# Transformer layer on one core: an interleaved prologue, maxima rows placed by ScalarE, two pairs of score banks in the last batch, and half of the gate and up weights split in the second stage

**Trace summary.** One profiled execution on the slowest core, in us unless ns is written; L12 is line 12 of the kernel. 1 busy time (PEld: TensorE's weight loads), 2 busy tenths in 40 slices (PEclk: granted clock), 3 DMA queues, 4 the chain that ended last, 5 costly groups with the idle time before them and its releaser, 6 DMA issues. The chain is left out here.

```text
span 804.2 us, 13930 instructions
## 1 busy us (share of the span) xinstructions
PE 699.6 (87%) x5328; PEld 515.1 (64%) x5328; DVE 560.9 (70%) x817; ACT 407.0 (51%) x574; POOL 308.1 (38%) x314
## 2 busy tenths in 40 slices
PE   4577487799998999997987996979999999999984
PEld 3455254365665656664654455768888988889884
DVE  5577345466776767678664463379899898998985
ACT  3632056467574766767565652444545354453522
POOL 5136357448574694842132421020404214041230
PEclk9796589799999999999899999799999999999996
DMA  4003916637367373736510501211021020210101
GB/s 139 1 4 123 147 24 163 104 98 173 105 175 139 96 199 104 201 86 172 129 53 5 213 24 66 65 53 27 7 73 52 26 78 0 78 35 19 52 1 53
DMA packets 48592, 67.62 MB, mean 84 GB/s; under 512 B 6232, under 2 KB 27224, under 8 KB 48536
## 3 DMA queue, kind: packets, MB, share of 16 engines
q1 hardware_dynamic: 48436, 66.74, 31.7%
q10 hardware_dynamic: 100, 0.13, 0.1%
HBM read 43.12 MB, written 23.07 MB: 82 GB/s over the span
## 5 line engine op out<-in xcount | busy, mean ns | idle before, releaser
L684 DVE TENSOR_REDUCE bmax<-mx_ps 128x8 f32<-128x1024 f32 (+1 forms) x150 | 183.5, 1223 | 127.0 <-PE mx_ps L918 126.5
L585 ACT ACTIVATE prob<-ex_ps 128x1024 f32<-128x1024 f32 x160 | 163.7, 1023 | 95.8 <-PE ex_ps L946 93.4
L450 POOL TENSOR_SCALAR_AFFINE_SELECT prob<-prob 128x512 f32<-128x512 f32 x128 | 81.7, 652 | 164.0 <-ACT prob L585 163.6
L1167 POOL TENSOR_TENSOR hm_l<-v_sb,hm_h 128x2048 fp32r<-128x2048 f32 x8 | 38.0, 4746 | 211.8 <-ACT hm_h L1221 211.8
L1444 PE MATMUL u_ps<-x1h,w_up_parts 128*128 128x512 f32 x256 | 91.3, 397 | 4.1 <-DVE v_sb L1293 4.1
L1444 PE MATMUL g_ps<-x1h,w_gate_parts 128*128 128x512 f32 x256 | 91.8, 399 | 1.4 <-DVE x1l L1284 1.4
L963 PE MATMUL pv_ps<-prob,v_sb 128*32 128x512 f32 (+3 forms) x1024 | 88.1, 465 | 0.0
L1207 ACT ACTIVATE qk_raw<-g_ps 128x512 f32<-128x512 f32 x64 | 37.8, 592 | 92.2 <-PE g_ps L1444 92.0
L903 PE MATMUL mx_ps<-mask_b,half_id 64*128 64x128 bf16 (+1 forms) x600 | 47.9, 240 | 26.2 <-DVE bmax L684 23.9
L903 PEld LDWEIGHTS mx_ps<-mask_b,half_id 64*128 64x128 bf16 x600 | 17.4, 95 | 78.4 <-DVE bmax L684 59.6
L1488 PE MATMUL d_ps<-wd_h,hm_h 128*128 128x256 f32 x224 | 63.3, 283 | 0.9 <-DVE hm_l L1361 0.4
(11 more groups left out here) (172 smaller groups left out, 1601.2 us busy)
## 6 DMA issues: line engine op xcount, KB each, us to landing
y_sb<-x SPq DMA_DIRECT2D x12, 512.0 KB, 4.3
xT_sb<-xT SPq DMA_DIRECT2D x8, 512.0 KB, 3.7
q_st<-q_parts SPq DMA_DIRECT2D x32, 128.0 KB, 4.0
k_st<-k_parts SPq DMA_DIRECT2D x32, 128.0 KB, 4.4
x<-y_sb SPq DMA_DIRECT2D x8, 512.0 KB, 3.1
xh<-x SPq DMA_DIRECT2D x8, 512.0 KB, 3.8
q_parts<-part_h SPq DMA_DIRECT2D x14, 256.0 KB
q_parts<-part_l SPq DMA_DIRECT2D x14, 256.0 KB
```

The costliest lines, as they stand in the source:

```text
L450: nc.gpsimd.affine_select(out=block, in_=block, compare_op=ALU.is_ge, fill=0.0, base=0, pattern=[[0, n], [1, P]], channel_multiplier=-1).t ...
L585: nc.scalar.activation(out, ex_ps[:], ACT.Exp).then_inc(ex_act, 1)
L684: nc.vector.tensor_reduce(out=out, in_=src, axis=AX.X, op=ALU.max).then_inc(mx_read, 1)
L1167: nc.gpsimd.tensor_tensor(hm_l[par][:, 0:4, :], h[0][:], hm_h[par][:, 0:4, :].bitcast(f32), ALU.subtract).then_inc(hm_ls[0], 1)
```

**Old kernel.**

| | us |
|---|---|
| median of 3 runs | 812.5 (811.11 to 817.47) |
| the profiled execution, device time | 805.91 |
| its span, first to last instruction | 804.2 |
| PE busy in the span | 699.6 (87%) |
| DVE busy | 560.9 (70%) |
| ACT busy | 407.0 (51%) |
| POOL busy | 308.1 (38%) |
| mean granted TensorE clock | 0.937 of full |

**Computes.**

```python
q, k, v = (x @ W.T for W in (Wq, Wk, Wv))     # 16 heads of 16; q and k get rotary embedding
attn = softmax(causal(q @ k.T / 4))           # per head, 512 x 512
x = layernorm(x + (attn @ v) @ Wo.T)
h = silu(x @ w_gate) * (x @ w_up)             # 256 -> 1024
h = keep the 2 largest of every 4 by magnitude
x = layernorm(x + h @ w_down)                 # 1024 -> 256
```

**Patch.**

- **Prologue.** Ahead of it stand 40 matmuls on `mask_b` that nobody reads (`WARM_UP`). Its list is written anew: R, QK and fills of batch 0 alternate, `repeat_heads(0)` stands ahead of the last tile's projection, batch 1's projections come earlier, its transposes T stand between the fills 8 and 12 instead of behind fill 14, and the first five fills of batch 1 and all four projections of batch 2 join the list. The five fills, as those of batch 0, use `mx_ps` and `ex_ps` in turn. POOL's `split_low(1)` waits until DVE has rotated batch 0, and POOL rotates batch 2 ahead of the loop. R's high parts get four buffers in `aT_h` and `aT_l`, so that `part_h` is free for T. ACT starts the spills of batch 1's high parts, SP those of the low parts. The ones rows are placed (`place_ones`) at nm instead of behind the last R. The loop begins at slot 0.
- **Batch 2** loses its own slots (`AT_2`, `ROPE_2_AT`, `QUARTER_2`) and takes those of the others.
- **Maxima's rows.** nm stands at slot -5 instead of -4. ACT instead of SP starts the DMAs, two a batch instead of four: the high row in slot -4, the low one in slot -3 behind `low_nm`.
- **Last batch.** Its score steps go to `ex_ps` and `mx_ps` in turn, and step n waits for exp n-2 instead of n-1. The 2 matmuls a slot are gone; the 24 behind the last slot stay.
- **Weights.** DVE splits only half a = 0 of gate and up in slots 5 to 8; half a = 1 (4 times a cast and a subtraction) is done in the second stage, behind `low_down` and ahead of the first `product`. `project` waits for the parts at k = 0 and k = 4.

The diff, cut:

```diff
-    ... ("nm", 0, -4) ...
+    ... ("nm", 0, -5) ...
-PROLOGUE = (
-    [("QK", 0, t) for t in range(4)] + [("R", 0, i) for i in range(8)] + [("QK", 1, 0), ("QK", 1, 1)]
-    + [("F", 0, f) for f in range(5)] + [("R", 0, i) for i in range(8, 12)]
-    + [("V", 0, 0), ("V", 0, 1), ("QK", 1, 2)] + [("F", 0, f) for f in range(5, 10)]
-    + [("R", 0, i) for i in range(12, 16)] + [("V", 0, 2), ("V", 0, 3), ("QK", 1, 3)]
-    + [("F", 0, f) for f in range(10, 15)] + [("T", 1, i) for i in range(4)] + [("F", 0, f) for f in range(15, 20)]
-    + [("QK", 2, 0), ("nm", 0, 0), ("QK", 2, 1)]
-)
+FIRST_FILLS = 5
+PROLOGUE = [
+    ("QK", 0, 0), ("QK", 0, 1), ("QK", 0, 2), ("QK", 0, 3), ("R", 0, 0), ("R", 0, 1), ("QK", 1, 0), ("R", 0, 2), ("R", 0, 3),
+    ("F", 0, 0), ("R", 0, 4), ("QK", 1, 1), ("F", 0, 1), ("R", 0, 5), ("F", 0, 2), ("R", 0, 6), ("F", 0, 3), ("R", 0, 7),
+    ("QK", 1, 2), ("F", 0, 4), ("V", 0, 0), ("V", 0, 1),
+    ("F", 0, 5), ("R", 0, 8), ("QK", 1, 3), ("F", 0, 6), ("R", 0, 9), ("V", 0, 2), ("V", 0, 3), ("F", 0, 7), ("R", 0, 10),
+    ("F", 0, 8), ("R", 0, 11), ("T", 1, 0), ("F", 0, 9), ("T", 1, 1),
+    ("F", 0, 10), ("R", 0, 12), ("T", 1, 2), ("F", 0, 11), ("R", 0, 13), ("T", 1, 3), ("F", 0, 12), ("R", 0, 14),
+    ("F", 0, 13), ("R", 0, 15), ("F", 0, 14), ("QK", 2, 0),
+    ("F", 0, 15), ("QK", 2, 1), ("F", 0, 16), ("F", 0, 17), ("F", 0, 18), ("F", 0, 19), ("QK", 2, 2),
+    ("nm", 0, 0), *[("F", 1, f) for f in range(FIRST_FILLS)], ("QK", 2, 3),
+]
+PLACE_AT = [-4, -3]
-G_FROM, G_TO = -5, SLOTS * (B - 1) + 51
-WARM_FROM, WARM, WARM_END = SLOTS * (B - 1), 2, 24
+G_FROM, G_TO = 0, SLOTS * (B - 1) + 51
+WARM_END, WARM_UP = 24, 40
...
+        def replica_h(i):
+            return (aT_h, aT_l)[i // 2 % 2][:, i % 2, :]
+        def step_banks(b, n):
+            return mx_ps if b == B - 1 and n % 2 else ex_ps
         def fill_banks(b, f):
-            return ex_ps if b == 0 and f % 2 else mx_ps
+            return ex_ps if FILLS * b + f < FILLS + FIRST_FILLS and f % 2 else mx_ps
...
+            pool.wait_ge(rope, 3 * NT)
             split_low(1)
...
+            def place_maxima(b, e):
+                if e == 0:
+                    act.wait_ge(nm_h, b + 1)
+                else:
+                    wait_evacuated(act, "nm", b, 0)
+                if b >= 2:
+                    act.wait_ge(ex_done, STEPS * (b - 1))
+                act.dma_start(q_st[b % 2][ROWS_MAX + e:P:ROWS].bitcast(f32),
+                              (nmaxT_h, nmaxT_l)[e][:].bitcast(f32)).then_inc(nm_dma, 16)
...
                 elif op == "T":
                     high_qkT(b, i)
+                    spill_first_high(i)
                 elif op == "nm":
+                    place_ones()
                     ev_nm(b)
-                    place_first_maxima()
-                if (op, i) == ("R", 15):
-                    place_ones()
+                    for e in range(2):
+                        place_maxima(b, e)
...
-                if STEPS * b + n:
+                if b == B - 1 and n == 1:
+                    pe.wait_ge(mx_read, FILLS * B)
+                elif b == B - 1 and n > 1:
+                    pe.wait_ge(ex_act, STEPS * b + n - 1)
+                elif STEPS * b + n:
                     pe.wait_ge(ex_act, STEPS * b + n)
+                if b == 0 and n == 0:
+                    pe.wait_ge(mx_read, FILLS + FIRST_FILLS - 1)
...
-                if WARM_FROM <= g < SLOTS * B:
-                    stay_warm(WARM)
...
             for a in range(HALVES):
                 low_down(a)
+            for n in range(4):
+                shared.split_weight(nc, dve, 1, n)
```

More of the change, by code:

```diff
@@ L78, in slot_of @@
         return None
[L79 to L82, removed]
+    return SLOTS * b + next(at for o, n, at in MISC if (o, n) == (op, i))
 def batch_at(g, at):
@@ L146, in halves, with split_weight @@
         return [self.v_sb0[:].rearrange("p t h c -> p t (h c)"), self.qk_rot[:]]
+    def split_weight(self, nc, dve, a, n):
+        pair, raw, c = (self.gate, self.up)[n // 2], self.raw_weights()[n // 2], n % 2
+        high, low = [pair[:, part, c, 4 * a:4 * a + 4, :] for part in range(2)]
+        part = raw.rearrange("p c (a q j) -> p c a j q", a=HALVES, j=4)[:, c, a]
+        nc.vector.tensor_copy(high, part).then_inc(self.w_parts, 1)
+        dve.wait_ge(self.w_parts, 2 * (4 * a + n) + 1)
+        nc.vector.tensor_tensor(low, part, high.bitcast(f32), ALU.subtract).then_inc(self.w_parts, 1)
     def raw_weights(self):
@@ L364, in fill_stack @@
                             sp.dma_start(dst[lo:lo + n, hh].bitcast(f32), src[at:at + n, hh]).then_inc(stack[b % 2][j], 16)
-            def place_maxima(b):
-                wait_evacuated(sp, "nm", b, 0)
-                if b >= 2:
-                    sp.wait_ge(ex_done, STEPS * (b - 1))
-                for hp in range(2):
-                    for e in range(2):
-                        at, maxima = ROWS * hp + ROWS_MAX + e, (nmaxT_h, nmaxT_l)[e]
-                        sp.dma_start(q_st[b % 2][at:at + 1].bitcast(f32),
-                                     maxima[HH * hp:HH * hp + HH].bitcast(f32)).then_inc(nm_dma, 16)
             def load_x(b):
@@ L398, in _ @@
             for g in range(G_FROM, G_TO):
-                if (b := batch_at(g, -2)) is not None and b > 0:
-                    place_maxima(b)
                 for i in range(4):
@@ L480, in _ @@
                 rope_op(pool, nc.gpsimd, 1, n)
+            split_high(2)
+            split_low(2)
             wait_made(pool, "R", 0, 15)
             nc.gpsimd.memset(v_sb[1][:], 1.0).then_inc(v_ones, 1)
-            split_high(2)
-            split_low(2)
+            for n in range(3 * NT):
+                rope_op(pool, nc.gpsimd, 2, n)
             for g in range(G_FROM, G_TO):
@@ L584, in exp_step @@
                        prob2[:].rearrange("p (hp r) n -> p hp (r n)", hp=2))[s]
-                nc.scalar.activation(out, ex_ps[:], ACT.Exp).then_inc(ex_act, 1)
+                nc.scalar.activation(out, step_banks(b, n)[:], ACT.Exp).then_inc(ex_act, 1)
             def ev_oT(b, j):
@@ L633, in _ @@
                         ev_oT(b, j)
+                for e in range(2):
+                    if (b := batch_at(g, PLACE_AT[e])) is not None and b > 0:
+                        place_maxima(b, e)
                 for u in range(2):
@@ L744, in mean_and_variance, with split_first_weight @@
                     nc.vector.bn_aggr(meanvar[:, t, :], stats[:, t, :]).then_inc(mv, 1)
-            views = []
-            for pair, raw in zip((shared.gate, shared.up), shared.raw_weights()):
-                v = raw.rearrange("p c (a q j) -> p c a j q", a=HALVES, j=4)
-                for c in range(NC):
-                    for a in range(HALVES):
-                        views.append([pair[:, part, c, 4 * a:4 * a + 4, :] for part in range(2)] + [v[:, c, a]])
-            def split_ffn_weight(n):
-                high, low, raw = views[n]
+            def split_first_weight(n):
                 if n == 0:
@@ L1003, in _ @@
             pe.wait_ge(idb_s, 4)
+            for _ in range(WARM_UP):
+                nc.tensor.matmul(mx_ps[:, 0, 0:2 * P], mask_b[:, 0, :], mask_b[:].rearrange("p n k -> p (n k)"),
+                                 start=True, stop=True)
             for op, b, i in PROLOGUE:
```

55 lines of the change are left out of this document (24 added, 31 removed), and 2 rows, old and new, of the table MISC.

**Predicted.** Weak places: a DMA-chain gap before the first score, batch 0 and the last batch; PE nearly gapless in the second stage. -20.7 - 7.8 - 3.5 - 6.5 + 0.3 = -38.2; 805.9 to 767.7, plus 6.6 to median: 774.3, range 759 to 793.

**Effect.** New time over old: 0.958, so faster.

The changed kernel takes 783.0 us (774.1 to 788.7, 4 runs) where the kernel before takes 814.7 beside it: ratio 0.958, interval 0.948 to 0.968. A second set of runs of both gave 778.9 and 809.0, ratio 0.964 (0.958 to 0.970). Ratios are of undisturbed runs alone, so they can differ from the ratio of two medians. The forecast was 774.3 with a range of 759 to 793: right in sign and inside the range, but 8.7 us too good in the first set and 4.6 in the second. Between the two profiled executions (805.9 and 785.05 us, spans 804.2 and 783.3) the gain is only 20.9 us.

The account below looks back on a forecast made before the run.

Parts of the forecast that it names:

- Prologue, forecast -20.7: Launch to first score step: reordered list and earlier transposes bring the first score at 81.5 instead of 102.16, 20.7 us earlier.
- step (d): Prologue's end: ones rows land at 74.6, then `low_nm` and five fills to 81.4, first score at 81.5.
- rival 1: Prologue stays held by DMAs or ACT's order: term only -14, batch 0 keeps 4 us of stall, 785 us; chance 0.10.
- Batch 0, -7.8: Loop's batch 0: with batch 2 rotated ahead of the loop it becomes like batch 1, 7.8 us less.
- Maxima's rows, -3.5: Batch boundaries: earlier row starts remove PE's 4.8 us of waits, ACT's starts cost 1.3, net -3.5 us.
- Rival 3: Loop: ACT's row starts and waits hold its exps; at 7 us each over seven boundaries 826.8 us; chance 0.03.
- Last batch, -6.5: Last batch: alternating banks shorten groups from 9.48 to 6.2 us from slot 9 on, 8 less 1.5 for the clock.
- Rival 2: Last batch: the clock falls to 1.2 GHz, four groups last 4.5 us longer than before, 785.3 us; chance 0.10.
- Half of the weights, +0.3: Second stage: four weight splits moved there stay hidden before PE's u at k = 2, price 0.3 us.
- the case priced at 3.3: Second stage: if PE ran at the higher clock level, u would be due about 3.3 us earlier, the splits' price.

Follow-up runs that it names:

- late splits: Changed kernel with the last batch's four weight splits from slot 10 instead of 5, and POOL's layer norm a slot later in every batch: 777.1 us.
- combined: Changed kernel with maxima rows and the prologue's ones rows started as one-partition DMAs, plus the moves of late splits: 778.1 us.
- all moves: Changed kernel with x loaded ahead of the second quarter's stack loads, the last quarter's loads held until the maxima rows land, plus late splits: 762.8 us.
- a quarter of x: Changed kernel loading only the first quarter of x for the residual sum in batches 1 to 7, so the output is not the reference's: 766.1 us.

**Why the prediction was right in sign, and where it failed.**

**Prologue, forecast -20.7, got -18.3 and -16.7.** The steps of the changed kernel in the timelines:

```profile
23.56 0.66 PE L860 MATMUL mi_ps<-ident,prob 128*128 128x128 f32 x2 [7.07 <-ACT v_sb L543]
...
69.97 0.35 DVE L708 TENSOR_REDUCE nmax<-bmax 128x64 f32<-128x192 f32 x1
70.06 1.40 ACTq L558 DMA_DIRECT2D w_up_parts<-nmaxT_l  x2
...
75.48 0.68 DVE L717 TENSOR_TENSOR nmaxT_l<-mi_ps,nmaxT_h 16x512 fp32r<-16x512 f32 x1 [5.16 <-DMA w_up_parts<-nmaxT_l]
...
80.81 1.21 DVE L702 TENSOR_REDUCE bmax<-mx_ps 128x8 f32<-128x1024 f32 x1
82.88 0.63 PE L821 MATMUL mi_ps<-wqkv_h,xl 128*128 128x512 f32 x1
83.87 0.40 PE L960 MATMUL ex_ps<-w_gate_parts,w_up_parts 50*128 50x512 f32 x2
```

The first R at 23.56 (forecast 24.0) and `low_nm` held by the ones rows are as put. Two sizes were off. The maxima end at 70.3 instead of 68.0: DVE's work was 37.1 us, as put, so its waits came to more than the 2.2 us allowed for the places where a projection stands between R and fill. Most of that was made good by the ones rows, which landed 5.4 us after their first start instead of 6.6: `low_nm` starts at 75.48, forecast 74.6, and the fifth fill is read by 82.0, forecast 81.4. The larger part of the 2.4 us by which the first score came late is the second size: behind the fifth fill PE still finishes QK(2, 3) (0.63 a matmul, to 83.5, at a granted clock of 0.50 from 80.5 on) and a further fill before the score at 83.87; step (d) let the score follow the fill at once. The stacks hardly held the fills (rival 1): the first fill of batch 1 started at 71.83, behind a wait of 0.57 us; they were forecast for 70.2.

**Batch 0, -7.8, got -9.2 and -9.3.** Right: the stall of 4.59 us is gone.

**Maxima's rows, -3.5, with batches 1 to 6 at +14.3 and +9.1.** This step failed. It let PE's waits of 4.8 us vanish because the rows start more than 2 us earlier: it concluded that an earlier start is an earlier landing. The one row of a boundary that was read the earlier trace rows gave 5.6 us from start to PE; here it was 10.1. The start was not what was late: between a batch's last spills and its end the DMA engines have 9 us of full work, which the kernel before had just cleared at this boundary (share 0.71 in the 4 us around it, above), and the earlier trace rows hid that, since the share over a whole batch is 0.55. Behind each of these waits the clock is down too: batch 4 opens with matmuls of 0.79 where 0.40 is usual, and over the 4 us behind the waits of batches 4, 5 and 6 the granted clock was 0.50, 0.57 and 0.55, at the same places of the kernel before 1.00. Of the 14.3 us, 11.8 lie in the gaps; batch 6 behind its gap is 4.3 longer (granted clock 0.76, before 0.92), the rest 1.8 shorter. Rival 3 (ACT's starts) is not what happened: a start took 0.5 us and ACT waited for PE. Why the backlog clears later in the changed kernel than before, with the same transfers in batches 3 to 6, is not settled. Rows and splits are excluded by the runs that put them back, and the banks stand in the last batch alone. The lower rate of the full DMA engines fits batch 4 (194 against 222 GB/s) and not batch 5 (205 against 209), and ahead of batch 6 the clock differs. A run that puts back the order of the prologue was not tried.

**Last batch, -6.5, got -6.1 and -7.5.** The mechanism is right: from slot 9 on a group takes 452.29 - 446.63 = 5.66 us, forecast 6.2, against 9.48. What holds the first nine slots is right in kind and was undersized (19.5 us, forecast 16.5):

```profile
433.78 1.04 POOL L476 TENSOR_TENSOR rstd<-vare,mhalf 128x4 f32<-128x4 f32 x1
...
435.38 1.23 POOL L455 TENSOR_SCALAR_AFFINE_SELECT prob<-prob 128x512 f32<-128x512 f32 x2
436.07 2.79 PE L977 MATMUL pv_ps<-prob,v_sb 128*32 128x384 f32 x24 [2.41 <-POOL prob L455]
...
439.88 0.63 DVE L152 CAST w_gate_parts<-v_sb 128x512 fp32r<-128x512 f32 x1 [10.31 <-DMA qk_raw<-w_down]
...
446.63 1.02 ACT L599 ACTIVATE prob<-ex_ps 128x1024 f32<-128x1024 f32 x1
452.29 1.04 ACT L599 ACTIVATE prob<-mx_ps 128x1024 f32<-128x1024 f32 x1
```

The weights land 13.7 us into the batch, as said. Not seen was POOL: with exps 0.9 us apart its layer norm of batch 5 comes ahead of a mask, PE waits 2.41 us, and then works at the lower clock (2.79 us for what takes 1.50). Late splits with the layer norm behind the mask removed both. Rival 2, the clock at its lower level through the batch, happened in no run: with two pairs of banks in turn and no idle matmuls the last batch took 27.7 to 32.2 us. In the run with late splits the granted clock was 1.00 throughout. In the two other runs with that order, combined and all moves, it was 0.94: there it fell for some us behind waits of 1.27 and 1.0 us of PE, in all moves

```profile
424.41 2.79 PE L979 MATMUL pv_ps<-prob,v_sb 128*32 128x384 f32 x24 [1.04 <-POOL prob L457]
```

while with late splits waits of 1.27 and 0.94 at the same place left it up. The passage of the Trainium skill that the prediction weighed (TensorE: Matmul & The Clock Gate, section A second HAM failure mode: psum-queue depth-cycling) reports for another kernel, in bf16, a clock that swings as PE cycles through banks. Here it fell once in some executions and not in another with the same order; the batch's exps then spanned 28.1 and 28.4 us against 27.7.

**Half of the weights, +0.3, got +0.8 and +0.6.** The second stage began at the higher level (granted clock 1.00 from 485 to 496 us, 0.73 from 505 to 516 before), the case priced at 3.3. PE waits for u behind the four splits, 2.07 us at k = 2,

```profile
493.91 1.27 DVE L1308 TENSOR_TENSOR v_sb<-u_ps,qk_raw 128x512 f32<-128x512 f32 x2
494.64 0.50 PE L1463 MATMUL u_ps<-x1h,w_up_parts 128*128 128x512 f32 x1 [2.07 <-DVE v_sb L1308]
```

and the rest of the stretch is 1.3 us shorter, which fits the clock that was low there before.

**The sum.** -38.2 was forecast; the profiles give -20.9 and -26.2, the medians -31.7 and -30.1. The rest is the step from profile to median: 6.6 us was added because the profiled execution of before lay below its runs, but that was no property of the kernel (that of after lies 2 us above its own). It hid a third to a half of the 13 to 18 us that were missed in batches 1 to 6: without it the forecast would have been 767.7, 15.3 us below the median. That the forecast came within 8.7 us is in that part luck.

**What to carry to other kernels.**

A DMA that is started earlier lands earlier only if the DMA engines have room, as the rows of batch 4 show: read the DMA share in the few us ahead of the wait, not over the stage. Where it is at 1, move or shrink the big transfers ahead of the small urgent one, and hold back those behind it that are not needed soon. When steps get shorter, look for work of another engine that was ordered by slot and now falls ahead of what the chain waits for.

**What the runs showed of the hardware.**

DMA engines at a share of about 1 moved 194 to 222 GB/s over the 9 us ahead of the boundaries of batches 3 to 5 of the two kernels, both ends of that in one execution of the kernel before: 222 ahead of batch 4, as shown above, and ahead of batch 3

```profile
237.80:246.80 9.00, 8.93 (x93) 5.37 (x92) 5.35 (x7) 6.54 (x11) 8.92 (x10) 1.00 1.05 194
```

The median landing of a 128 KB load over a batch was 2.9 us in that execution, 3.8 at another batch of it, and 4.4 with the rows back on SP. A wait that hangs on such a landing varies with it: the gap of batch 4 was 8.1 and 4.5 us in two executions of one kernel. A small DMA behind such a backlog can stand still for long: the first piece of a row started at 261.96 moved at 269.4.

Batch 6, with the same 371 matmuls, took 48.8 us in the first execution of the changed kernel, at a granted clock of 0.76 with PE busy for 43.5 us, and 40.8 in the run with late splits at 1.00:

```profile
372.80:413.60 40.80, 34.30 (x371) 21.34 (x371) 25.93 (x38) 27.46 (x35) 11.67 (x20) 1.00 0.12 40
```

With a quarter of x, which leaves POOL's order as it was, it took 40.9, at 1.00 too. In a stretch of sparse work 8 us go with the clock.
